# One more head of lag before the value matmuls, four buffers of transposed halves, and the fourth softmax chunk multiplied on VectorE

### What is the reference?

```python
h = tok_ref(x, ...)                                   # 4 x 512 x 128
h = h + attn0(layernorm(h), Wq, Wk, Wv, Wu)           # 8 heads of width 128, causal
h = h + ffn0(layernorm(h), ...)                       # weights W + sum_e g[b,e] * tv_W[e]
h = h + attn1(layernorm(h), w_q, w_k, w_v, w_out)     # 8 heads of width 64, no mask
h = h + experts(layernorm(h), ...)                    # 64 experts, the best 42 of each token

def attention(x):                                     # per sequence and head
    dot = (x Wq_h) (x Wk_h)^T
    weights = softmax(dot)
    return sum_h weights (x Wv_h) Wu_h
```

### What was edited?

The value matmuls of head n-2 now stand in step n (before, those of head n-1), and the projection of head n-3. The four chunks have a pair of buffers each for the transposed halves (before, two pairs in turn), for which the float32r arena grows and the float32 one shrinks; the second layer's head matrices are loaded in four quarters in place of one piece, and some loads are issued at other points. GpSimd multiplies three chunks of each head by their reciprocals and VectorE the fourth. Inside a step all four lists have a new order, and the side work of the feed-forward network and the router starts two steps later.

```diff
-        PTHI = [ra(13312 + 1024 * i, 512) for i in range(2)]
-        PTLO = [ra(13824 + 1024 * i, 512) for i in range(2)]
+        PTHI = [ra(at, 512) for at in (13312, 14336, 18688, 19712)]
+        PTLO = [ra(at, 512) for at in (13824, 14848, 19200, 20224)]
...
-            return H * (b + 1)
+            return H * (b + 1) + 2
...
# GpSimd, shares_of(n)
-                for k in range(4):
+                for k in range(3):
...
# ScalarE, step(n)
                     act.wait_ge(s["pt_mm"], 4 * m + k + 1)
-                    if 4 * m + k >= 2:
-                        act.wait_ge(s["av"], 4 * m + k - 1)
-                    A(PTHI[k % 2][:, lo:512], bank(3 + k % 2)[:, lo:512], ACT.Copy).then_inc(s["pt_hi"], 1)
-                if first and layer(n) == 1:
+                    if m:
+                        act.wait_ge(s["av"], 4 * m + k - 3)
+                    A(PTHI[k][:, lo:512], bank(3 + k % 2)[:, lo:512], ACT.Copy).then_inc(s["pt_hi"], 1)
+                if first:
                     exps(0)
                 if second:
                     part(0)
-                    part(1)
-                if first and layer(n) == 0:
-                    exps(0)
                 if first:
                     exps(1)
+                if second:
+                    part(1)
+                if n + 1 < NH:
+                    query(n + 1)
                 beside(n, "a")
                 if second:
                     part(2)
                 if first:
                     exps(2)
                 beside(n, "b")
-                if second:
-                    part(3)
-                if n + 1 < NH:
-                    query(n + 1)
+                if third:
+                    p = n - 2
+                    act.wait_ge(s["av"], 4 * p + 4)
+                    A(OHI[p % 2], bank(6), ACT.Copy).then_inc(s["o_hi"], 1)
                 if first:
                     exps(3)
                 if second:
-                    act.wait_ge(s["av"], 4 * m + 4)
-                    A(OHI[m % 2], bank(6), ACT.Copy).then_inc(s["o_hi"], 1)
+                    part(3)
                 beside(n, "c")
...
# VectorE, step(n): the list after the change
+                if first:
+                    top(0)
+                if third:
+                    part(n - 2, 3)
...
+                if first:
+                    top(1)
+                if second:
+                    part(n - 1, 0)
+                if first:
+                    over(0, 2)
+                if second:
+                    part(n - 1, 1)
+                if n + 1 < NH:
+                    query(n + 1)
+                beside(n, "a")
+                if first:
+                    top(2)
+                if second:
+                    part(n - 1, 2)
+                if first:
+                    over(2, 3)
+                beside(n, "b")
+                if first:
+                    top(3)
                 if third:
                     p = n - 2
                     dve.wait_ge(s["o_hi"], p + 1)
                     V.tensor_tensor(OLO[p % 2], bank(6), OHI[p % 2].bitcast(F32), ALU.subtract).then_inc(s["o_lo"], 1)
                 if first:
+                    over(3, 4)
+                    w = seen(layer(n), ORDER[layer(n)][3])
+                    dve.wait_ge(s["rden"], 3 * n + 3)
+                    V.tensor_scalar(PB[i][:, 3, 0:w], PB[i][:, 3, 0:w], RDEN[:, 4 * i + 3:4 * i + 4], None, ALU.mult)\
+                        .then_inc(s["p_done"], 1)
                 beside(n, "c")
...
# TensorE, step(n): the list after the change
                 if first:
                     scores(n, 0)
                     scores(n, 1)
+                for k in range(2):
+                    if third:
+                        mix(n - 2, k)
+                    if second:
+                        turn(n - 1, k)
+                if n + 1 < NH:
+                    query(n + 1)
+                if first:
+                    scores(n, 2)
+                beside(n, "a")
+                if third:
+                    mix(n - 2, 2)
                 if second:
+                    turn(n - 1, 2)
                 if first:
                     scores(n, 3)
+                beside(n, "b")
+                if third:
+                    mix(n - 2, 3)
+                if second:
+                    turn(n - 1, 3)
+                if fourth:
+                    project(n - 3)
                 beside(n, "c")
```

More of the change, by code:

```diff
@@ L60, in vocabulary_tower @@
         MKB = sb("mask_bf16", [128, 128], BF16)
-        FA = sb("arena_f32", [128, 21064], F32)
-        RA = sb("arena_f32r", [128, 18688], F32R)
+        FA = sb("arena_f32", [128, 19272], F32)
+        RA = sb("arena_f32r", [128, 20736], F32R)
         SM = sb("small", [128, 256], F32)
@@ L75, in vocabulary_tower @@
         SQB = fa(0, 512)
-        RW_ = fa(20032, R_ALL)
-        V2T = FA[0:64, 20032 + R_ALL:20032 + R_ALL + 128]
+        RW_ = fa(17984, R_ALL)
+        V2T = FA[0:64, 17984 + R_ALL:17984 + R_ALL + 128]
         TOKI = fa(512, 2048).bitcast(I32)
@@ L81, in vocabulary_tower @@
         TOKF = fa(2560, 2048)
[L82 to L87, removed]
+        TAB = fa(15917, 768)
+        PH = fa(16685, 384)
+        KQ = fa(17069, 384)
+        VE = fa(17453, 128)
+        VH = fa(17581, 40)
+        VSQ = fa(17621, 128)
         THI, TLO = ra(0, 768), ra(768, 768)
@@ L91, in vocabulary_tower @@
         PB = [fa(512 + 2048 * i, 2048).rearrange("p (i t) -> p i t", i=4) for i in range(2)]
-        WL = fa(4608, 4096).rearrange("p (w c) -> p w c", w=4)
+        WL = fa(6656, 4096).rearrange("p (w c) -> p w c", w=4)
+        WP = [FA[0:DH1, 4608 + 1024 * i:5632 + 1024 * i].rearrange("p (w c) -> p w c", w=4) for i in range(2)]
         XTB = [ra(1024 * i, 1024) for i in range(2)]
@@ L104, in vocabulary_tower @@
         RDEN = SM[:, 16:24]
[L106 to L112, removed]
+        TV = fa(6656, 9 * P0).rearrange("p (e c) -> p e c", e=9)
+        WM = fa(17984, P0)
+        H1F = [fa(at, 512) for at in (15917, 16429)]
+        GF1 = fa(16941, 128)
+        GF2 = fa(17069, 8)
+        GF2B = fa(17077, 8)
+        GMB = fa(17085, 128)
         G1HI, G1LO = ra(18432, 128), ra(18560, 128)
@@ L123, in vocabulary_tower @@
         HG = [fa(512 + 1024 * i, 1024) for i in range(4)]
[L124 to L132, removed]
+        CB = [fa(6668 + 2048 * i, 2048) for i in range(2)]
+        CT = FA[0:E, 10764:10764 + T]
+        LG = fa(12812, 1024).rearrange("p (c e) -> p c e", c=16)
+        PR = fa(13836, 1024).rearrange("p (c e) -> p c e", c=16)
+        CW = fa(14860, 1024).rearrange("p (c e) -> p c e", c=16)
+        LW = fa(16896, 16 * (E + PADS)).rearrange("p (c e) -> p c e", c=16)
+        RWT = fa(19016, E)
+        RBT = fa(19080, E)
+        EB2 = FA[0:E, 19144:19144 + 128]
         HHI = [ra(1024 * i, 1024) for i in range(2)]
@@ L170, in vocabulary_tower @@
         cbd = [sem(f"ld_comb{i}") for i in range(2)]
+        wp = [sem(f"ld_pair{i}") for i in range(2)]
         block = ctx.enter_context(nc.Block())
@@ L219, in vocabulary_tower @@
                   "turned": (7, "b"), "first": (7, "c")}
-        HEADS = {0: (28, "b"), 1: (30, "b"), 2: (32, "a"), 3: (36, "b")}
+        HEADS = {0: (30, "b"), 1: (32, "b"), 2: (33, "a"), 3: (34, "c")}
         def start_of(b):
-            return H * (b + 1)
-        PLACES = [((H * bb - 1, "a"), ("tokens", bb)) for bb in range(2 * B)]
+            return H * (b + 1) + 2
+        PLACES = [((H * bb - 3, "a"), ("tokens", bb)) for bb in range(2 * B)]
         PLACES += [(HEADS[p], ("heads", p)) for p in HEADS]
@@ L258, in _ @@
             sp.dma_start(WL, a0).then_inc(ld["a0"], 16)
+            for p in range(2):
+                sp.dma_start(WP[p], a1[:, :, 256 * p:256 * p + 256]).then_inc(ld["a1"], 16)
+            sp.wait_ge(s["mn_lo"], H)
+            sp.wait_ge(s["mn_hi"], H)
             sp.dma_start(TV, ffn.rearrange("e p c -> p e c")).then_inc(ld["ffn"], 16)
@@ L264, in _ @@
             sp.dma_start(GF2B, gfc2b.partition_broadcast(128)).then_inc(ld["ffn"], 16)
[L266 to L269, removed]
+            for p in range(2, 4):
+                sp.wait_ge(s["side_read"], until("heads", p - 2))
+                sp.dma_start(WP[p - 2], a1[:, :, 256 * p:256 * p + 256]).then_inc(wp[p - 2], 16)
             sp.dma_start(RWT, rw).then_inc(ld["moe"], 16)
@@ L279, in shares @@
                     .then_inc(cbd[i], 16)
+            sp.wait_ge(s["side_read"], until("heads", 3))
             for e in range(NW):
+                if e == 3:
+                    sp.wait_ge(s["mod"], E0 * B)
                 weights(e, e)
@@ L397, in shares_of @@
                         .then_inc(s["p_pool"], 1)
+                beside(n, "c")
             for c in range(NC):
@@ L653, in _ @@
             query(0)
-            for n in range(NH + 1):
+            for n in range(NH + 2):
                 step(n)
@@ L1006, in step @@
             def step(n):
```

(56 more changed lines are left out.)

20 lines of the change are left out of this document (9 added, 11 removed).

### What did one profiled run look like?

The page is one execution under the profiler, slowest core; times in us unless marked ns, Lnnn a source line. Parts: engine busy times, 40 slices in busy tenths (PEclk is TensorE's granted clock), DMA queues, the critical chain, the costliest instruction groups (busy, mean ns, idle before and its releaser), DMA issues.

```text
span 1455.6 us, 20129 instructions
## 1 busy us (share of the span) xinstructions
PE 1368.6 (94%) x6566; PEld 1086.2 (75%) x6566; DVE 1201.5 (83%) x1752; ACT 1002.6 (69%) x1603; POOL 670.8 (46%) x748
## 2 busy tenths in 40 slices
PE   5899889898989999899699999999999999999998
PEld 4688677776767777677468888888888888888886
DVE  5577858778687777877479999999999999999998
ACT  5566556655656666666457777777777777777776
POOL 0334345545555545343424554455455545545550
PEclk9899999999999999999789999999999999999999
DMA  6100000000000000000023322332332233223331
GB/s 242 29 1 1 1 0 1 2 1 1 20 14 0 1 1 1 1 1 1 1 79 131 122 109 109 139 113 108 114 138 108 108 125 128 108 108 133 120 137 58
DMA packets 21706, 95.15 MB, mean 65 GB/s; under 512 B 2960, under 2 KB 3472, under 8 KB 13200
## 3 DMA queue, kind: packets, MB, share of 16 engines
q1 hardware_dynamic: 21648, 94.42, 17.6%
HBM read 92.83 MB, written 1.57 MB: 65 GB/s over the span
## 4 chain that ended last, share of the span: by engine, by line
PE 76%; DVE 13%; ACT 6%; issue 2%; POOL 2%; DMA 0%; DVEq 0%; ACTq 0%
PE banks L175 21%; PE banks L177 20%; PE banks L176 20%; PE banks L1374 3%; DVE arena_f32r L1021 3%; DVE arena_f L875 3%; DVE small L1014 2%; PE banks L1358 2%; PE banks L1361 2%; PE banks L1354 2%; ACT arena_f32r L623 1%; DVE arena_f32r L1031 1%; ACT arena_f L614 1%; PE banks L1204 1%; ACT arena_f32r L647 1%
## 5 line engine op out<-in xcount | busy, mean ns | idle before, releaser
L1089 DVE TENSOR_TENSOR arena_f<-arena_f 128x1024 f32<-128x1024 f32 x256 | 351.6, 1374 | 28.9 <-DMA arena_f<-comb 13.0
L175 PE MATMUL banks<-arena_f32r 128*128 128x512 f32 (+3 forms) x848 | 342.6, 404 | 34.5 <-DVE arena_f32r L1021 31.0
L395 POOL TENSOR_TENSOR arena_f<-arena_f,small 128x512 f32<-128x512 f32 (+3 forms) x256 | 227.0, 905 | 314.0 <-DVE small L1027 314.0
L1085 DVE TENSOR_TENSOR arena_f32r<-arena_f,arena_f32r 128x1024 fp32r<-128x1024 f32 x256 | 346.4, 1353 | 15.2 <-ACT arena_f32r L664 14.4
L688 ACT ACTIVATE arena_f<-banks,arena_f 128x1024 f32<-128x1024 f32 x252 | 282.4, 1121 | 82.0 <-PE banks L177 82.0
L177 PE MATMUL banks<-arena_f32r 128*128 128x512 f32 (+3 forms) x848 | 327.0, 386 | 0.0
L176 PE MATMUL banks<-arena_f32r 128*128 128x512 f32 (+3 forms) x848 | 326.6, 385 | 0.0
L409 POOL TENSOR_TENSOR arena_f32r<-arena_f,constants 128x256 fp32r<-128x256 f32 x128 | 168.6, 1317 | 342.0 <-DMA arena_f<-in_ew 312.3
L664 ACT ACTIVATE arena_f32r<-arena_f 128x1024 fp32r<-128x1024 f32 x256 | 272.9, 1066 | 77.0 <-PE banks L177 75.3
L175 PE MATMUL banks<-normed_hi,arena_f32r 128*128 128x512 f32 x596 | 241.0, 404 | 5.7 <-ACT arena_f L669 5.7
L177 PE MATMUL banks<-normed_hi,arena_f32r 128*128 128x512 f32 x596 | 238.0, 399 | 0.0
(11 more groups left out here) (180 smaller groups left out, 1638.6 us busy)
## 6 DMA issues: line engine op xcount, KB each, us to landing
arena_f<-comb SPq DMA_DIRECT2D x63, 1024.0 KB, 4.7
arena_f<-in_ew SPq DMA_DIRECT2D x64, 257.0 KB, 2.7
arena_f<-in_ffn SPq DMA_DIRECT2D x1, 4630.5 KB, 21.2
arena_f<-in_a SPq DMA_DIRECT2D x1, 2048.0 KB, 10.3
arena_f<-in_tok SPq DMA_DIRECT2D x1, 1024.0 KB, 4.9
arena_f<-in_a SPq DMA_DIRECT2D x1, 1024.0 KB, 8.1
out<-residual SPq DMA_DIRECT2D x2, 512.0 KB, 2.6
comb<-arena_f SPq DMA_DIRECT2D x1, 512.0 KB, 4.2
```

What stands on the lines that cost most here:

```text
L175: pe.matmul(o, w_hi, x_hi, start=start, stop=False, **kw)
L395: P.tensor_tensor(PB[i][:, k, 0:w], PB[i][:, k, 0:w], RDEN[:, 4 * i + k:4 * i + k + 1].to_broadcast([128, w]), ALU.mult)\
L1085: V.tensor_tensor(HLO[k % 2], HG[k % 4], HHI[k % 2].bitcast(F32), ALU.subtract).then_inc(s["hl"], 1)
L1089: V.tensor_tensor(HG[k % 4], HG[k % 4], CB[i][:, 1024 * (k % 2):1024 * (k % 2) + 1024], ALU.mult)\
```

### How fast was the old version?

| | before |
|---|---|
| median of 3 runs | 1456.8 us |
| profiled execution, its own time | 1457.37 us |
| span of its trace | 1455.6 us |
| TensorE matmul busy | 1368.6 us (94%) |
| VectorE busy | 1201.5 us (83%) |
| ScalarE busy | 1002.6 us (69%) |
| GpSimd busy | 670.8 us (46%) |
| TensorE, 100 to 200 us | 92.14 us, granted clock 0.98 |
| TensorE, 200 to 300 us | 89.45 us, granted clock 0.95 |
| TensorE, 560 to 640 us | 74.76 us of 80, granted clock 1.00 |
| TensorE, 760 to 1440 us (experts) | 680.00 us of 680 |

### What did the forecast say?

No engine was taken as full in the heads; in-order TensorE stops in each step. Stops of 42.5 + 10.0 = 52.5 us, two thirds taken as gain: 1456.8 - 35 = 1422 us, range 1397 to 1448.

### Did it help?

Run time stayed within half a per cent, down by 0.37%.

| | before | after |
|---|---|---|
| median of 6 runs | 1456.2 us | 1450.9 us |
| lowest to highest | 1454.3 to 1460.2 us | 1449.8 to 1453.0 us |
| profiled execution, its own time | 1457.37 us | 1452.95 us |
| span of its trace | 1455.6 us | 1451.1 us |

The ratio is 0.9963 with a 95% interval of 0.9951 to 0.9974: faster by 5.3 us, where 35 us had been forecast.

The account below looks back on a forecast made before the run.

Parts of the forecast that it names:

- 35 us had been forecast: Predicted gain in the 64 heads of attention: two thirds of 52.5 us of TensorE stops, 1456.8 to 1422 us.
- of 52.5 us of stops, two thirds come back as time: TensorE stops in the heads, 42.5 us before value matmuls plus 10.0 us before transposes; 35 us taken as gain.
- the third, 17.5 us: Part of the heads' stops not counted as gain, because ScalarE and VectorE still exchange scores and VectorE is fuller.
- a stop of 0.42 us in a late step: Example of TensorE's stop before a head's value matmuls; two such stops lie 10.54 us apart.
- The 42.5 us in the sum: Weight loads' wait before value matmuls for VectorE's low half of the transposed weights; the lag takes most away.
- The start, the expert stage and the drain keep their work: Outside the heads, the start, the expert stage and the drain after the last head were claimed unchanged.
- At most 44 us added to VectorE, little of it on the path: Fourth multiply moved from GpSimd to VectorE in each head: at most 64 x 0.69 = 44 us, little on the path.
- The risk that was named: ScalarE's early output copy and VectorE's step-end multiply lengthen each step 0.3 us: 19 us, 1476 us; slower by over 0.3%: 0.12.
- The direction was right: Whole kernel faster by over 0.3%, chance 0.82; within 0.3%, chance 0.06.

### Why the gain was a seventh of the forecast

**The main cause.** The stops that the lag took away came back at other places of the same steps. By the waits of the matmuls, 30.7 us before the value matmuls and 6.4 us before the transposes are gone, and 22.1 us before the scores (for the exponentials that free their bank) and 11.9 us before the transposes (for the subtractions that free theirs) are new: 34.0 us for 37.1. Two thirds of the stop before the value matmuls (19.9 of 30.2 us) stood in the twelve steps in which VectorE adds up the feed-forward weights. There VectorE was nearly full already, busy for 34.62 of 38.72 us in the three mixing steps of the last sequence, and 34.73 of 38.94 after. A step cannot be shorter than VectorE's list, so little could be won there, and nothing was: a mixing step took 10.46 us in the first layer before and 11.01 after, and 12.95 and 13.60 in the second.

How much of the missing gain the weight additions hold back was measured: with seven of the eight cut from 1029 to 8 columns in both kernels, the change is worth 12.4 us in place of 5.3 (1433.2 and 1420.8 us), so some 7 of the 30 us that are missing. A part of these 7 us can be TensorE's clock: in the heads it stood at the lower of its two levels for 34.1 us before and 45.7 after, and with the additions cut for 21.8 and 12.4. What holds back the other 23 us is not shown; most of the stops came back without the additions too (16.3 us before the value matmuls and 5.6 before the transposes gone, 10.0 before the scores and 7.0 before the transposes new).

**The failed step: of 52.5 us of stops, two thirds come back as time.** The stops did go. What was too small is the third, 17.5 us, that the prediction took off for the engines' handing scores to each other and for a fuller VectorE: the new stops alone are 34.0 us, and of the 52.5 us a tenth, 5.3 us, came back. Two things stand behind it.

- It was not asked in which steps the stops stood. The example taken, a stop of 0.42 us in a late step, comes from the regime where the change does pay: bare late steps went from 10.30 to 9.43 us each. But bare steps of the first layer had next to no gap (7.03 and 6.99 us), and the steps with side work, 499.0 us before, took 498.2 after.
- Two thirds was a guess. No row was read for the room that the other engines had in the steps with the stops.

The 42.5 us in the sum were idle time of the weight loads; the matmuls themselves show 30.7 us at the same place. That choice is not what failed: in four bare late steps the weight loads show 2.7 us of stops before the value matmuls and the matmuls 2.0, and with the lag these steps became 3.5 us shorter (41.20 and 37.74 us).

**"The start, the expert stage and the drain keep their work".** The drain did not: the last head and what follows took 17.3 us before and 23.1 after. One head's value matmuls moved from the first steps to the end, where the first three steps took 5.4 us less. Besides, the selection of experts for the third sequence, placed two steps later, now falls behind the last head on VectorE's list, ahead of the low half of the last head's output, for which TensorE waited 4.0 us in the drain. VectorE's groups in the drain of the kernel after, 678 to 702 us (busy us, mean ns, idle before):

```profile
L937 DVE MATCH_REPLACE8 arena_f<-small,arena_f 128x66 f32<-128x66 f32 x12 | 2.4, 215 | 0.0
L1068 DVE TENSOR_TENSOR arena_f32r<-banks,arena_f32r 128x512 fp32r<-128x512 f32 x3 | 2.1, 689 | 3.1 <-ACT arena_f32r L650 3.1
L933 DVE MAX8 small<-arena_f 128x8 f32<-128x66 f32 x12 | 1.8, 215 | 0.0
```

None of these MAX8 and MATCH_REPLACE8 operations stood there before; in that kernel they stood two steps earlier, so they are moved and not added. What their new place costs was not timed by itself.

**"At most 44 us added to VectorE, little of it on the path".** The bound held: the 64 multiplies took 25.8 us. That little of it is on the path fits the kernel with the lag only: with all four multiplies given back to GpSimd the kernel took 1453.2 us, 0.999 of before, so the multiply does not eat the gain. In the old order the same multiply, moved alone, cost 7 us (ratio 1.0048).

**The risk that was named**, 0.3 us more in each step by an exchange between ScalarE and VectorE, did not come in bare steps: both kinds became shorter. The mixing steps did become longer, by 0.55 us in the first layer and 0.65 in the second, and ScalarE waits longer for the row maxima, 133.8 us where it was 77.9. So the risk was real in these twelve steps, and the prediction gave it no place in its sum beyond the third taken off.

**The direction was right** (ratio 0.9963), and so was the mechanism in the late steps of the second layer; the time, 1450.9 us, lies above the range of 1397 to 1448.

**What stays open.** Spreading the additions over four steps makes the kernel before 20 us faster (1433.6 us) and the kernel after not at all (1451.1 us). With the lag a spread mixing step takes 10.21 us against 8.97 in the first layer and 12.72 against 11.86 in the second; VectorE is busy for 0.59 and 0.76 us more of it, of which the multiply is 0.33 and 0.51, and most of the rest in the first layer is additions that take longer (44.7 us against 41.1 for the 32 of them). In the spread kernel with the lag, moving two reciprocals later on VectorE's list (1452.5 us) only moved VectorE's wait to the subtraction behind, and moving the fourth subtraction back to its own step (1459.7 us) moved TensorE's stop from the transposes to the scores. Why the order with the lag makes no use of the room is not settled.

### What carries over to other kernels?

Before a wait's total is priced, split it by the kind of step it stands in, and look which other engine is nearly full there: here the stop in steps where VectorE was 89% busy came back under another name. More lag paid where the waiting engine had gaps and the others had room; where one engine was over-full for a few steps, spreading its side work was worth nearly four times as much (20 us against 5.3), and only without the lag. And a deeper pipeline moves work from the beginning to the end, so the drain is to be priced too.

### What did the runs show of the hardware that was not expected?

**One addition, two durations.** VectorE's weight-mixing addition reads two tensors from SBUF. The source view of after (min/median/max ns):

```profile
L882 DVE SCALAR_TENSOR_TENSOR arena_f<-arena_f,small x32: 1271/1287/2152, 168.2 to 461.4; 128x1029 f32<-128x1029 f32 x32
```

The longest of them in the timeline of after (start, us, instruction, idle before and releaser):

```profile
338.35 1.04 POOL L401 TENSOR_TENSOR arena_f<-arena_f,small 128x512 f32<-128x512 f32 x1 [2.77 <-DVE small L1034]
...
339.33 2.15 DVE L882 SCALAR_TENSOR_TENSOR arena_f<-arena_f,small 128x1029 f32<-128x1029 f32 x1
339.35 1.04 POOL L354 TENSOR_TENSOR residual<-residual,small 128x512 f32<-128x512 f32 x1
...
341.40 0.68 DVE L1021 TENSOR_REDUCE small<-banks 128x1 f32<-128x512 f32 x1
...
342.11 0.69 ACT L621 ACTIVATE arena_f<-banks,small 128x512 f32<-128x512 f32 x1 [2.48 <-DVE small L1021]
...
343.79 1.29 DVE L882 SCALAR_TENSOR_TENSOR arena_f<-arena_f,small 128x1029 f32<-128x1029 f32 x1
...
343.96 1.17 POOL L334 TENSOR_TENSOR small<-small 128x4 f32<-128x4 f32 x1 [3.57 <-DVE small L850]
```

It takes 0.86 us more than the median while GpSimd works in SBUF, and the next row maximum, and with it ScalarE's exponential, comes that much later. It ends 1.09 us after GpSimd's second operation does (341.48 and 340.39 us). Seven of the 32 additions in this trace took over 1.4 us; each began while a GpSimd operation was under way, and the other six ended 1.09 us after that operation. The other way round, the GpSimd operation at 343.96 us, which began inside an addition, took 1.17 us and ended 0.05 us after it, where the next one of that width took 0.20. So in these instances the two took turns. The Trainium skill (GPSIMD Engine Reference, section Specifications) says that GpSimd shares its SBUF interfaces with VectorE and contends with VectorE instructions that read two SBUF inputs. The trace agrees with it, 2.15 us against 1.29. With all four multiplies back on GpSimd the 32 additions took 46.9 us in place of 44.4.

**A multiply cheaper than its bound.** Of the same width, VectorE's new multiply in SBUF and its subtraction from PSUM, in the groups by form of after, 40 to 760 us (busy us, mean ns, idle before):

```profile
L1028 DVE TENSOR_TENSOR arena_f32r<-banks,arena_f32r 128x512 fp32r<-128x512 f32 x160 | 109.8, 686 | 32.4 <-ACT arena_f32r L630 31.5
...
L1073 DVE TENSOR_SCALAR arena_f<-arena_f,small 128x512 f32<-128x512 f32 x32 | 15.9, 497 | 1.1
```

497 ns against 686 ns, so 0.69 us for each multiply was a safe bound in the second layer. In the first layer the multiply is 128x128 and took 308 ns, no less than a subtraction of that width (291 ns).

**The clock falls behind a stop.** The windows of after for TensorE in a mixing step (length, busy us and matmuls, granted clock, DMA share, GB/s):

```profile
449.00:451.00 2.00, 1.63 (x9) 1.00 0.00 0
451.00:453.00 2.00, 0.00 (x0) 1.00 0.00 0
453.00:455.00 2.00, 1.70 (x5) 0.70 0.00 0
455.00:457.00 2.00, 2.00 (x8) 0.50 0.04 8
457.00:459.00 2.00, 2.00 (x12) 0.95 0.00 0
```

TensorE stands for 2.67 us before a score matmul, and then has the lower of its two levels (1.2 GHz, 0.50) for some 3 us, with 8 matmuls in 2 us where there are 12 at a granted clock of 0.95. The heads spent 34.1 us at the lower level before and 45.7 us after, and 21.8 and 12.4 us with the weight additions cut. So part of what this stop costs comes after it; how much that is in all was not measured by itself.
